# Scan stage of an eight-core kernel: C stored once per direction over 128 rows, skip terms shared with VectorE, experts' first loads after the scan

## The chip, the cores and the metric

One Trainium2 chip; the same program runs on all 8 of its cores, with no traffic between them. Each core has TensorE (PE), VectorE (DVE), ScalarE (ACT), GpSimd (POOL) and SyncE (SP), which here issues all DMAs. The metric is the device time in microseconds of the slowest core; lower is better.

## The reference

A bidirectional state-space layer, a post-layernorm, four layers of attention with a mixture of experts, and again a post-layernorm. Only the first is touched:

```python
zxBCdt = u @ in_proj_w.T
xBC = silu(dwconv(xBC_og, conv1d_w, conv1d_b))
# forward and flipped sequence, each with its own B, C, dt
def step(hstate, inp):
    dec_t, dt_t, x_t, B_t, C_t = inp
    hstate = hstate * dec_t[..., None, None] + einsum('bh,bhn,bhp->bhpn', dt_t, B_t, x_t)
    y = einsum('bhpn,bhn->bhp', hstate, C_t)
    return (hstate, y)
y = shift(scan_forward) + flip(shift(scan_backward))
y = y + repeat(x_og @ D_w.T + D_b, HEADDIM) * x_og        # the skip term
un = y * rstd * rms_w * silu(z)
return un @ outproj_w.T
x = layernorm(x + scan_layer(x)); x = layernorm(x + ffn(x))
```

Two sequences of 1024 tokens with 128 features; 4 heads of 64, state size 64, inner width 256. Four cores share a sequence.

## The kernel before

All tensors of the scan stage live in one large tile, `arena`, cut into views in a fixed order; the attention and expert stages cut the same tile anew. Order on each engine is the order of the code; engines meet at semaphores written by hand.

The stage runs like this. TensorE projects the input (L1608). VectorE convolves most columns tap by tap (L1169, L1174), TensorE the rest with diagonal matrices (L1629); ScalarE applies Silu (L897, L901). Features come in four blocks of 128 rows: two of x, one of B (block 2) and one of C (block 3). B and C hold the forward direction in rows 0 to 63 and the backward one in rows 64 to 127. C goes to `c_pad`, one column longer at each end, so that a shift by one token is an offset. GpSimd clears those two columns ahead, in its list of fills (L766); ScalarE and VectorE wait for the first 4 fills (`s_cstep`). Transposes (L1672) then make `xb`, x and B by token.

The scan is chunked: 8 tiles of 128 tokens, in 16 units `v`, even ones forward (`d` = 0) and odd ones backward (`d` = 1), `c = v // 2`. Per unit:

- `decays(v)` on TensorE: L1686 and L1688 build the exponents of the decay for four heads (512 columns), L1690 multiplies B with C, over the 64 rows of its direction, and raises `s_eg`.
- ScalarE: four exponentials (L958), `dec`. Then `skip` (L941), for v = 1 to 8: the skip term of the unit before, four activations that write `y`; `s_yi`.
- VectorE: `mix` = dec times the product (L1291). Then `combine(v - 1)`: add the own products to `y` (L1248; it waits for `s_yi` and `s_y`), scale the part from the state (L1254), in odd units form the new state (L1260), add (L1266).
- `products(v)` on TensorE: L1702, eight passes of 128 columns, waits for mix. In odd units L1709 makes the new state's input, with 64 output columns at a time. From c = 1 on L1714 multiplies C with the state, again over 64 rows, and raises `s_y`.
- GpSimd: scaled inputs (L826, L832) and the aged state (L842).

TensorE's order is decays(v), products(v - 1), decays(v + 1), and so on. A float32 matmul runs as two passes, so L1690 and L1714 are counted twice in the trace. From v = 11 on ScalarE also squares finished tiles (L949), and VectorE gates them (L1280). After the last unit come transposes (L1731), the out-projection (L1745; `s_so` counts its four parts), the sum and normalisation (L1320, L1306 to L1311) and layer 0.

SP's queue: inputs and tables, weights of the first two groups, then `load_down(0)` (1024 KB) and three `load_expert` (256 KB each) at once at the start. After these come, in the order of the slots of the layers, weights (`load_qkv`, L696) and the swaps of halves for the rotary embedding (L729), each behind a wait.

Of the kernel before, what the change touches and what calls it, by code (L numbers as in the profile page):

```python
# [10 lines left out]
ALU = mybir.AluOpType  # L11
# [304 lines left out]
def build(nc, u_tok, u_feat, w_in, conv_w, w_scan_out, rope, rope_own, mask_own, select_own, w_attn, w_o, w_layer,  # L316
          w_gate_up, w_down, out):
    with ExitStack() as ctx:
# [103 lines left out]
        SEQP = SEQ + 2 * PAD  # L422
        proj = cut(4, SEQP, new=True)
        xbT = cut(3, SEQ)
        c_pad = cut(SEQ + 2)
        xb = cut(NT, DI + P)
        gates = cut(NT, DI)
        unT = cut(2, SEQ)
# [19 lines left out]
        exp_t = cut(NCHUNK, SH)  # L448
        d_t = cut(NT, SH)
        exp_a = cut(2 * SH)  # L450
        assert at[0] <= SCAN_END, (at[0], SCAN_END)


        taps_of = unT.rearrange("p a b -> p (a b)")
# [76 lines left out]
        s_dd = sem("s_dd")  # L531
        s_skip = sem("s_skip")
        s_yi = sem("s_yi")
        s_xdt = sem("s_xdt")
        s_xw = sem("s_xw")
        s_aged = sem("s_aged")
# [79 lines left out]

        def c_cols(t, d):

            return c_pad[d * SN:(d + 1) * SN, t * P + 2 * d:t * P + 2 * d + P]

        def tiles_done(p):

# [55 lines left out]
        def _(sp):  # L678
# [33 lines left out]
            for i in range(2):  # L712
                load_qkv(i)
                load_wo(i)
                load_layer(i)
            load_down(0)
            for j in range(R_STAGE):
                load_expert(j)
# [42 lines left out]
        def _(pool):  # L761
# [9 lines left out]

            fill(proj[:, :, 0:PAD], 0.0)
            fill(proj[:, :, PAD + SEQ:SEQP], 0.0)
            fill(c_pad[:, 0:1], 0.0)
            fill(c_pad[:, SEQ + 1:SEQ + 2], 0.0)
            fill(ident[:, :], 0.0)
            fill(ident_b[:, :], 0.0)
            fill(causal_b[:, :], 0.0)
# [92 lines left out]
        def _(act):  # L871
            for j in CONV_ORDER:
                for c in range(NCH):
                    i = CONV_ORDER.index(j) * NCH + c

                    act.wait_ge(s_pj, i + 1)
                    if i == 0:

                        act.wait_ge(s_cstep, 4)
                    act.activation(proj[:, j, PAD + c * CW:PAD + (c + 1) * CW], bank(i % 4), ACT.Copy)\  # L880
                        .then_inc(s_pje, 1)

# [6 lines left out]
            def silu(part):  # L889
                j, col, n = part  # L890
                cols = slice(col, col + n)
                if part in conv_pe:

                    i = conv_pe.index(part)
                    act.wait_ge(s_cpe, i + 1)
                    dst = c_pad[:, 1 + col:1 + col + n] if j == 3 else xbT[:, j, cols]
                    ins = act.activation(dst, bank(4 + i)[:, 0:n], ACT.Silu, bias=cb[:, j:j + 1])  # L897
                else:

                    act.wait_ge(s_conv, conv_dve.index(part) + 1)  # L900
                    ins = act.activation(xbT[:, j, cols], xbT[:, j, cols], ACT.Silu)  # L901
                ins.then_inc(s_silu, 1)
# [49 lines left out]
            for v in range(NV):  # L952

                act.wait_ge(s_eg, v + 1)
                if v >= 2:
                    act.wait_ge(s_mix, v - 1)
                for h in range(SH):
                    ins = act.activation(dec[:, v % 2, h, :], bank(v % 2)[:, h * P:(h + 1) * P], ACT.Exp,  # L958
                                         bias=ncum[:, v, h:h + 1])
                ins.then_inc(s_dec, 1)  # L960
                if v == 1:

                    act.wait_ge(s_skip, 1)
                    act.wait_ge(s_trd, CT)
                if 1 <= v <= NT:
                    skip(scan_unit(v - 1)[2])
                if v > NT + 2 and v % 2 == 1:
                    tile_squares((v - NT - 3) // 2)
# [177 lines left out]
        def _(dve):  # L1146
# [7 lines left out]


            dve.wait_ge(s_in2, 48)
            dve.wait_ge(s_cstep, 4)
            taps = [0]

            def convolve(*parts):  # L1160
# [77 lines left out]
            def combine(v):  # L1238
                c, d, t = scan_unit(v)

                dve.wait_ge(s_y, v + 1)
                if v < NT:

                    dve.wait_ge(s_yi, v + 1)
                else:

                    dve.wait_ge(s_yr, NT)
                ins = dve.tensor_tensor(by_pairs(y[:, t, :]), by_pairs(y[:, t, :]), own_products(v), ALU.add)  # L1248
                if c:
                    vs[0] += 2  # L1250
                    ins.then_inc(s_vs, 1)

                    dve.wait_ge(s_yr, v - 1)
                    dve.tensor_tensor(heads(tmp[:, v % 2, :]), heads(bank(6 + d)[:, DI:2 * DI]),  # L1254
                                      exp_e[:, v, :].unsqueeze(2).to_broadcast([P, SH, SP]), ALU.mult).then_inc(s_vs, 1)
                if d and c < NCHUNK - 1:
                    if c:

                        dve.wait_ge(s_aged, c)
                        dve.tensor_tensor(state, aged[:, c % 2, :], bank(7)[:, 0:DI], ALU.add).then_inc(s_st, 1)  # L1260
                    else:
                        dve.tensor_copy(state, bank(7)[:, 0:DI]).then_inc(s_st, 1)
                if c:

                    dve.wait_ge(s_vs, vs[0])
                    ins = dve.tensor_tensor(y[:, t, :], y[:, t, :], tmp[:, v % 2, :], ALU.add)  # L1266
                ins.then_inc(s_yr, 1)
# [16 lines left out]
            for v in range(NV + 1):  # L1284
                if v < NV:
                    c, d, t = scan_unit(v)

                    dve.wait_ge(s_dec, v + 1)
                    if v >= 2:
                        dve.wait_ge(s_y, v - 1)  # L1290
                    dve.tensor_tensor(mix[:, v % 2], dec[:, v % 2],  # L1291
                                      bank(2 + v % 2)[:, 0:P].unsqueeze(1).to_broadcast([P, SH, P]), ALU.mult)\
                        .then_inc(s_mix, 1)
                if v >= 1:
                    combine(v - 1)

                if v > NT + 1 and v % 2 == 1:
                    tile_variances((v - NT - 3) // 2)
                if v > NT + 2 and v % 2 == 0:
                    gated((v - NT) // 2 - 2)  # L1300
# [297 lines left out]
        def _(pe):  # L1598
# [79 lines left out]

            def decays(v):
                c, d, t = scan_unit(v)  # L1680
                rows = slice(d * SN, (d + 1) * SN)
                if v >= 2:

                    pe.wait_ge(s_dec, v - 1)
                    pe.wait_ge(s_mix, v - 1)
                pe.matmul(bank(v % 2), unit_rows[:, v:v + 1].to_broadcast([P, P]),  # L1686
                          cum_heads.rearrange("p h t -> p (h t)"), start=True, stop=False)
                pe.matmul(bank(v % 2), ident_b[:, :], order_b[:, d, :].unsqueeze(1).to_broadcast([P, SH, P]),  # L1688
                          start=False, stop=True)
                pe.matmul(bank(2 + v % 2)[:, 0:P], xbT[rows, 2, t * P:(t + 1) * P], c_cols(t, d),  # L1690
                          start=True, stop=True).then_inc(s_eg, 1)

            def products(v):
# [17 lines left out]
                if c > 0:  # L1711

                    pe.wait_ge(s_st, c)
                    ins = pe.matmul(bank(6 + d)[:, DI:2 * DI], c_cols(t, d), state[d * SN:(d + 1) * SN, :],  # L1714
                                    start=True, stop=True)
                ins.then_inc(s_y, 1)

# [303 lines left out]
```

## Time and profile before

| | us |
|---|---|
| median of 3 runs | 1390.7 |
| lowest, highest | 1390.42, 1396.6 |
| the profiled execution | 1382.65 |
| its span, slowest core | 1380.9 |
| spans of the cores | 1374.0 to 1380.9 |
| TensorE busy | 1270.4 (92%) |
| ScalarE busy | 987.3 (71%) |
| VectorE busy | 937.1 (68%) |
| GpSimd busy | 122.2 (9%) |

Times in the rows are microseconds from the start of the span of core 2, the slowest. The span runs from the first to the last instruction; the execution's time has 1.75 us more around it. The scan's loop lies between 51 and 101 us, the first item of layer 0 at 121 us; everything else is the four layers. Matmuls are pipelined: a row's duration includes the time through the array, so what a matmul costs the next one is read from start to start.

### The profile page before, as it was taken

To read this page: it belongs to the slowest core of one execution; us is meant where nothing else is said; L and a number is where in the kernel's file an instruction comes from. 1 tells how busy PE (TensorE), PEld (TensorE's weight loads), DVE (VectorE), ACT (ScalarE), POOL (GpSimd) and SP (SyncE) were. 2 spreads that over 40 slices of the span, in tenths; PEclk is the share of its full clock that TensorE was granted. 3 is DMA by queue.
4 is the path that set the end of the run, shared out by engine and by line. 5 is a ranking of instruction groups with operands and counts; after the bars stand their busy time and mean duration, and the time that the engine had idled before them with its cause. 6 is when DMAs were issued, how large, how long until landed. Compare 5 with 4: busy or idle time off the path is not lost.

```text
span 1380.9 us, 25801 instructions; the slowest of 8 cores (1374.0 to 1380.9 us)
## 1 busy us (share of the span) xinstructions
PE 1270.4 (92%) x8579; PEld 980.8 (71%) x8579; DVE 937.1 (68%) x1925; ACT 987.3 (71%) x2466; POOL 122.2 (9%) x137
## 2 busy tenths in 40 slices
PE   7895889999999989999999999899999999988987
PEld 3653667777778866677777787667777778866766
DVE  6676888876644688887675367788876644657844
ACT  3653888878775678898787566888878765657854
POOL 2341000000002220000000022100000002220001
PEclk9996999999999999999999999999999999989998
DMA  5001121101001231110010013221101001121100
GB/s 180 2 0 35 48 57 45 26 20 30 13 18 43 68 95 45 45 45 22 18 28 7 28 54 90 64 53 43 26 21 24 24 13 43 52 72 39 43 13 28
DMA packets 36226, 55.89 MB, mean 40 GB/s; under 512 B 7808, under 2 KB 17024, under 8 KB 35584
## 3 DMA queue, kind: packets, MB, share of 16 engines
q1 hardware_dynamic: 36096, 54.23, 14.8%
q8 instruction: 72, 1.18, 0.4%
q14 instruction: 58, 0.48, 0.1%
HBM read 32.05 MB, written 0.13 MB: 23 GB/s over the span
## 4 chain that ended last, share of the span: by engine, by line
PE 65%; issue 14%; DVE 11%; ACT 6%; DMA 1%; SPq 1%; POOL 1%; ACTq 0%; DVEq 0%; POOLq 0%
PE ps_o L1892 13%; PE ps_t L1869 12%; PE ps_s L1846 8%; PE ps_s L1848 6%; PE ps_t L1927 5%; PE ps_s L1752 3%; PE ps_s L1753 3%; PE ps_s L1754 3%; PE ps_o L1810 3%; ACT arena L1059 2%; DVE arena L1174 2%; PE ps_s L1853 1%; PE ps_t L1702 1%; PE ps_o L1879 1%; DVE qs L1430 1%
## 5 line engine op out<-in xcount | busy, mean ns | idle before, releaser
L1437 DVE TENSOR_REDUCE negmax<-ps_s 128x1 f32<-128x1024 f32 (+7 forms) x416 | 316.9, 770 | 124.9 <-PE ps_s L1853 122.1
L1036 ACT ACTIVATE arena<-ps_t 128x512 f32<-128x512 f32 (+3 forms) x624 | 294.4, 516 | 122.2 <-PE ps_t L1869 121.5
L1059 ACT ACTIVATE arena<-ps_s,negmax 128x1024 f32<-128x1024 f32 (+7 forms) x416 | 322.2, 775 | 33.9 <-DVE negmax L1437 31.4
L1869 PE MATMUL ps_t<-ident,arena 128*128 128x128 f32 x1920 | 280.7, 274 | 8.2 <-ACT arena L1036 4.0
L1846 PE MATMUL ps_s<-k_hi,qs 128*128 128x512 f32 (+2 forms) x624 | 251.8, 404 | 15.3 <-ACT arena L1059 9.5
L1892 PE MATMUL ps_o<-arena 128*64 128x256 f32 x1920 | 230.2, 384 | 6.3 <-issue 6.2
L1869 PEld LDWEIGHTS ps_t<-ident,arena 128*128 128x128 f32 x1920 | 209.0, 141 | 14.7 <-issue 8.7
L1848 PE MATMUL ps_s<-k_lo,qs 128*128 128x512 f32 (+2 forms) x624 | 214.8, 351 | 0.0
L1892 PEld LDWEIGHTS ps_o<-arena 128*64 128x64 f32 x1920 | 132.0, 136 | 76.1 <-issue 22.9
L1846 PEld LDWEIGHTS ps_s<-k_hi,qs 128*128 128x128 f32 x624 | 118.4, 190 | 72.2 <-issue 54.9
L1473 DVE TENSOR_TENSOR arena<-arena,ps_s 128x512 f32<-128x512 f32 (+1 forms) x112 | 72.4, 647 | 97.3 <-ACT arena L1073 93.1
L1848 PEld LDWEIGHTS ps_s<-k_lo,qs 128*128 128x128 f32 x624 | 118.9, 191 | 12.2
L858 POOL TENSOR_TENSOR x<-x,arena 128x512 f32<-128x512 f32 x48 | 63.7, 1327 | 653.0 <-ACT arena L1087 653.0
L1073 ACT ACTIVATE arena<-ps_s 128x512 f32<-128x512 f32 (+1 forms) x112 | 63.3, 570 | 64.2 <-PE ps_s L1754 64.0
L1752 PE MATMUL ps_s<-h_hi,wg_hi 128*128 128x512 f32 (+1 forms) x224 | 93.0, 415 | 15.7 <-DVE wg_lo L1547 8.9
L1927 PEld LDWEIGHTS ps_t<-arena 128*128 128x128 f32 x832 | 101.5, 193 | 4.2 <-DVE arena L1473 0.2
L1927 PE MATMUL ps_t<-arena 128*128 128x128 f32 x832 | 102.9, 276 | 0.0
L1460 DVE TENSOR_TENSOR arena<-ps_o,r_out 128x256 f32<-128x256 f32 x104 | 43.9, 422 | 75.3 <-PE ps_o L1892 58.4
L1087 ACT ACTIVATE arena<-ps_t,comb 128x128 f32<-128x128 f32 x208 | 59.9, 368 | 48.5 <-PE ps_t L1927 48.5
L1059 ACT ACTIVATION_READ_ACCUMULATOR arena<-ps_s,negmax 128x1 f32 x416 | 93.3, 224 | 0.0
L1853 PE MATMUL ps_s<-causal_b,ident_b 128*128 128x128 bf16 x384 | 88.6, 231 | 0.0
L1753 PE MATMUL ps_s<-h_lo,wg_hi 128*128 128x512 f32 (+1 forms) x224 | 87.2, 389 | 0.0
(218 smaller groups left out, 1829.6 us busy)
## 6 DMA issues: line engine op xcount, KB each, us to landing
arena<-arena SPq DMA_DIRECT2D x328, 64.0 KB, 2.0
arena<-w_gate_up SPq DMA_DIRECT2D x56, 256.0 KB, 2.7
wqkv<-w_attn SPq DMA_DIRECT2D x28, 192.0 KB, 2.5
arena<-w_down SPq DMA_DIRECT2D x4, 1024.0 KB, 6.9
wo<-w_o SPq DMA_DIRECT2D x28, 128.0 KB, 2.1
wlay<-w_layer SPq DMA_DIRECT2D x4, 133.0 KB, 5.6
hT<-u_feat SPq DMA_DIRECT2D x2, 256.0 KB, 4.5
x<-u_tok SPq DMA_DIRECT2D x1, 512.0 KB, 6.8
```

Of the source, the lines that this page charges most:

```text
L1036: act.activation(prob_t[:, quad, p, hh, k0:k1, :], ps_t[:, ch % 2, 0:(k1 - k0) * P].rearrange("p (k n) -> p k n", n=P), ACT.Copy).then_inc ...
L1059: act.activation(prob[:, n % R_PROB, 0:w], scores_of(n, 0, w), ACT.Exp, bias=negmax[:, n % R_ROW:n % R_ROW + 1], accum_out=rowsum[:, n % R ...
L1437: dve.tensor_reduce(negmax[:, n % R_ROW:n % R_ROW + 1], scores_of(n, 0, UNITS[n][6] * P), AX.X, ALU.max, negate=True).then_inc(s_m, 1)
L1473: dve.tensor_tensor(a_t[:, yi % 2, fh, 0:n], sg[:, m % 2, 0:n], bank(m % 2 * 2 + 1)[:, 0:n], ALU.mult)\
L1752: pe.matmul(dst, w_hi, hi, start=True, stop=False)
L1753: pe.matmul(dst, w_hi, lo, start=False, stop=False)
L1846: pe.matmul(dst, q, k_hi[:, g, k0 * P:k0 * P + w], start=True, stop=False)
L1848: ins = pe.matmul(dst, q, k_lo[:, g, k0 * P:k0 * P + w], start=False, stop=not last)
L1853: ins = pe.matmul(scores_of(n, *cols), ident_b[:, :], mask[:, :], start=False, stop=True)
L1869: ins = pe.transpose(ps_t[:, ch % 2, k % CT * P:(k % CT + 1) * P], prob[:, n % R_PROB, k * P:(k + 1) * P], ident[:, :])
L1892: ins = pe.matmul(head_rows(j)[hh * HD:(hh + 1) * HD], v_all[:, kt, g * HD:(g + 1) * HD], prob_t[:, j % 2, :, hh, kt, :], start=(kt == 0), ...
L1927: ins = pe.matmul(bank(4 + yi % 2)[:, t * P:(t + 1) * P], a_t[:, yi % 2, fh, t * P:(t + 1) * P], wd[:, e, fh * P:(fh + 1) * P], start=(fh ...
```

## The change

C is stored twice as wide, one plane per direction; each plane has its 64 rows filled and the other 64 at zero. L1690 and L1714 then contract over all 128 rows, with the whole of B and the whole state against a plane of C. GpSimd clears all of `c_pad` in one fill (2 x 1026 columns) instead of two fills of one column, so the fills waited for are 3. The Silu of block 3 becomes two activations of 64 rows each, one into each plane. The views behind `c_pad` move up by 1026 columns, and the last of them now lie where `wd` and `w_stage`, the experts' weights, begin; so SP waits for the last part of the out-projection before it issues the four first loads of those. The skip term of forward tiles stays on ScalarE (v = 1, 3, 5, 7); that of backward tiles is one VectorE multiplication of 128x256 in the same turns, behind mix; combine waits for `s_yi` or `s_yd` accordingly. Lines move: L1686, L1688, L1690, L1702, L1709, L1714 become L1703, L1705, L1707, L1719, L1726, L1731; L941 and L958 become L948 and L965; L1248, L1260, L1266, L1291 become L1258, L1270, L1276, L1301, and the new multiplication is L1309.

```diff
-        c_pad = cut(SEQ + 2)
+        c_pad = cut(2, SEQ + 2)
...
-        assert at[0] <= SCAN_END, (at[0], SCAN_END)
+        assert at[0] <= ARENA, at[0]
...
-            return c_pad[d * SN:(d + 1) * SN, t * P + 2 * d:t * P + 2 * d + P]
+            return c_pad[:, d, t * P + 2 * d:t * P + 2 * d + P]
...
+            sp.wait_ge(s_so, NT // 2)
             load_down(0)
             for j in range(R_STAGE):
                 load_expert(j)
...
-            fill(c_pad[:, 0:1], 0.0)
-            fill(c_pad[:, SEQ + 1:SEQ + 2], 0.0)
+            fill(c_pad[:, :, :], 0.0)
...
-                    dst = c_pad[:, 1 + col:1 + col + n] if j == 3 else xbT[:, j, cols]
-                    ins = act.activation(dst, bank(4 + i)[:, 0:n], ACT.Silu, bias=cb[:, j:j + 1])
+                    if j == 3:
+                        for d in range(2):
+                            rows = slice(d * SN, (d + 1) * SN)
+                            ins = act.activation(c_pad[rows, d, 1 + col:1 + col + n], bank(4 + i)[rows, 0:n], ACT.Silu,
+                                                 bias=cb[rows, j:j + 1])
...
-                if 1 <= v <= NT:
+                if v <= NT and v % 2 == 1:
                     skip(scan_unit(v - 1)[2])
...
-                if v < NT:
-                    dve.wait_ge(s_yi, v + 1)
+                if v < NT and d == 0:
+                    dve.wait_ge(s_yi, c + 1)
+                elif v < NT:
+                    dve.wait_ge(s_yd, c + 1)
...
+                if v < NT and v % 2 == 1:
+                    dve.tensor_tensor(heads(y[:, scan_unit(v)[2], :]), heads(xb[:, scan_unit(v)[2], 0:DI]),
+                                      d_t[:, scan_unit(v)[2], :].unsqueeze(2).to_broadcast([P, SH, SP]), ALU.mult)\
+                        .then_inc(s_yd, 1)
...
-                pe.matmul(bank(2 + v % 2)[:, 0:P], xbT[rows, 2, t * P:(t + 1) * P], c_cols(t, d),
+                pe.matmul(bank(2 + v % 2)[:, 0:P], xbT[:, 2, t * P:(t + 1) * P], c_cols(t, d),
...
-                    ins = pe.matmul(bank(6 + d)[:, DI:2 * DI], c_cols(t, d), state[d * SN:(d + 1) * SN, :],
+                    ins = pe.matmul(bank(6 + d)[:, DI:2 * DI], c_cols(t, d), state,
```

TensorE's instructions keep their order and number. VectorE, turns 7 and 8 of the scan (L1291 is mix, the rows up to the next L1291 are combine of the unit before), first before, then changed:

```order
L1291 TENSOR_TENSOR arena<-arena,ps_s 128x512 [waits s_y,s_dec]
L1248 TENSOR_TENSOR arena<-arena,ps_t 128x256 [waits s_yi,s_y]
L1254 TENSOR_TENSOR hn<-ps_o,arena 128x256 [waits s_yr]
L1266 TENSOR_TENSOR arena<-arena,hn 128x256 [waits s_vs]
L1291 TENSOR_TENSOR arena<-arena,ps_s 128x512 [waits s_y,s_dec]
L1248 TENSOR_TENSOR arena<-arena,ps_t 128x256 [waits s_yi,s_y]
L1254 TENSOR_TENSOR hn<-ps_o,arena 128x256 [waits s_yr]
L1260 TENSOR_TENSOR arena<-arena,ps_o 128x256 [waits s_aged]
L1266 TENSOR_TENSOR arena<-arena,hn 128x256 [waits s_vs]
```

```order
L1301 TENSOR_TENSOR arena<-arena,ps_s 128x512 [waits s_y,s_dec]
L1309 TENSOR_TENSOR arena<-arena 128x256
L1258 TENSOR_TENSOR arena<-arena,ps_t 128x256 [waits s_yi,s_y]
L1264 TENSOR_TENSOR hn<-ps_o,arena 128x256 [waits s_yr]
L1276 TENSOR_TENSOR arena<-arena,hn 128x256 [waits s_vs]
L1301 TENSOR_TENSOR arena<-arena,ps_s 128x512 [waits s_y,s_dec]
L1258 TENSOR_TENSOR arena<-arena,ps_t 128x256 [waits s_yd,s_y]
L1264 TENSOR_TENSOR hn<-ps_o,arena 128x256 [waits s_yr]
L1270 TENSOR_TENSOR arena<-arena,ps_o 128x256 [waits s_aged]
L1276 TENSOR_TENSOR arena<-arena,hn 128x256 [waits s_vs]
```

The multiplication of the backward tile stands behind the odd turn's mix and ahead of combine; the backward combine no longer waits for ScalarE.

SP's queue at the end of the first loads and at the first swaps, before and changed:

```order
L703 DMA wlay<-w_layer 128x266
L710 DMA arena<-w_down 128x2048
L706 DMA arena<-w_gate_up 128x512 x3
L696 DMA wqkv<-w_attn 128x384 [waits s_qlo] x2
L729 DMA arena<-arena 32x512 [waits s_sf]
```

```order
L704 DMA wlay<-w_layer 128x266
L711 DMA arena<-w_down 128x2048 [waits s_so]
L707 DMA arena<-w_gate_up 128x512 x3
L697 DMA wqkv<-w_attn 128x384 [waits s_qlo] x2
L732 DMA arena<-arena 32x512 [waits s_sf]
```

The place is the same; the experts' loads have a wait of their own now, and everything below stands behind it.

## Rows read from the trace of the kernel before

**Rows 1.** Busy time by stretch: length, PE, PEld, DVE, ACT, POOL, clock, DMA, GB/s.
```profile
52.00:95.00 43.00, 42.12 (x223) 26.74 (x222) 27.90 (x60) 26.53 (x101) 20.37 (x28) 1.00 0.00 1
```

**Rows 2.** Timeline of TensorE, one pair: start, duration, line, operands.
```profile
64.40 0.50 PE L1686 MATMUL ps_s<-k_hi 128*128 128x512 f32 x1
64.74 0.39 PE L1688 MATMUL ps_s<-arena,ident_b 128*128 128x512 bf16 x1
65.06 0.49 PE L1690 MATMUL ps_s<-arena 64*128 64x128 f32 x2
65.48 1.16 PE L1702 MATMUL ps_t<-arena 128*128 128x128 f32 x8
66.57 0.70 PE L1714 MATMUL ps_o<-arena 64*128 64x256 f32 x2
67.19 0.49 PE L1686 MATMUL ps_s<-k_hi 128*128 128x512 f32 x1
...
69.35 0.65 PE L1709 MATMUL ps_o<-arena 128*64 128x256 f32 x4
69.94 0.70 PE L1714 MATMUL ps_o<-arena 64*128 64x256 f32 x2
70.56 0.50 PE L1686 MATMUL ps_s<-k_hi 128*128 128x512 f32 x1
```

**Rows 3.** Timeline of ScalarE and VectorE in the same pair.
```profile
65.59 1.14 ACT L958 ACTIVATE arena<-ps_s,arena 128x128 f32<-128x128 f32 x4 [1.29 <-PE ps_s L1690]
66.60 1.07 ACT L941 ACTIVATE arena<-arena 128x64 f32<-128x64 f32 x4
66.76 0.69 DVE L1291 TENSOR_TENSOR arena<-arena,ps_s 128x512 f32<-128x512 f32 x1 [0.83 <-ACT arena L958]
...
71.34 0.41 DVE L1260 TENSOR_TENSOR arena<-arena,ps_o 128x256 f32<-128x256 f32 x1
```

**Rows 4.** Timeline of VectorE and TensorE, last units.
```profile
90.48 1.59 DVE L1280 SCALAR_TENSOR_TENSOR arena<-arena,rstd 128x256 f32<-128x256 f32 x2
...
98.52 1.16 PE L1702 MATMUL ps_t<-arena 128*128 128x128 f32 x8 [0.46 <-DVE arena L1291]
```

**Rows 5.** Timeline of TensorE, 128-row matmuls behind each other, elsewhere.
```profile
36.67 3.62 PE L1652 MATMUL ps_s<-arena,hT 128*128 128x256 f32 x16
...
148.08 1.16 PE L1776 MATMUL ps_o<-x,select 128*128 128x128 f32 x8 [1.55 <-ACT arena L1017]
148.99 0.48 PE L1846 MATMUL ps_s<-k_hi,qs 128*128 128x512 f32 x1
149.31 0.40 PE L1848 MATMUL ps_s<-k_lo,qs 128*128 128x512 f32 x1
149.55 0.23 PE L1853 MATMUL ps_s<-causal_b,ident_b 128*128 128x128 bf16 x1
```

**Rows 6.** Timeline of VectorE, the longest L1266.
```profile
80.47 0.80 DVE L1266 TENSOR_TENSOR arena<-arena,hn 128x256 f32<-128x256 f32 x1
```

**Rows 7.** Timeline of GpSimd and ScalarE, start.
```profile
1.38 0.71 POOL L766 MEMSET arena<- 128x256 f32 x3
...
7.03 0.60 ACT L880 ACTIVATE arena<-ps_s 128x512 f32<-128x512 f32 x1 [4.65 <-PE ps_s L1608]
...
45.42 0.94 ACT L901 ACTIVATE arena<-arena 128x512 f32<-128x512 f32 x2 [3.21 <-DVE arena L1174]
```

**Rows 8.** SP's timeline; last, DMA issues to 150 us: KB each, us to landing.
```profile
14.05 1.71 SPq L706 DMA_DIRECT2D arena<-w_gate_up  x3
...
123.38 15.95 SPq L729 DMA_DIRECT2D arena<-arena  x16
...
arena<-w_down SPq DMA_DIRECT2D x1, 1024.0 KB, 8.9
```

**Rows 9.** Timeline of TensorE, and busy time of the stretch after (as rows 1).
```profile
103.28 1.16 PE L1745 MATMUL ps_s<-arena 128*128 128x128 f32 x8 [1.95 <-ACT arena L976]
...
104.00:105.00 1.00, 1.00 (x8) 1.00 (x8) 0.82 (x3) 0.00 (x0) 0.00 (x0) 0.66 0.00 0
```

More of the change, by code:

```diff
@@ L533, in build @@
         s_yi = sem("s_yi")
+        s_yd = sem("s_yd")
         s_xdt = sem("s_xdt")
@@ L877, in _ @@
                     if i == 0:
-                        act.wait_ge(s_cstep, 4)
+                        act.wait_ge(s_cstep, 3)
                     act.activation(proj[:, j, PAD + c * CW:PAD + (c + 1) * CW], bank(i % 4), ACT.Copy)\
@@ L895, in silu @@
                     act.wait_ge(s_cpe, i + 1)
-                    dst = c_pad[:, 1 + col:1 + col + n] if j == 3 else xbT[:, j, cols]
-                    ins = act.activation(dst, bank(4 + i)[:, 0:n], ACT.Silu, bias=cb[:, j:j + 1])
+                    if j == 3:
[3 more added lines that the diff above has]
+                                                 bias=cb[rows, j:j + 1])
+                    else:
+                        ins = act.activation(xbT[:, j, cols], bank(4 + i)[:, 0:n], ACT.Silu, bias=cb[:, j:j + 1])
                 else:
@@ L1156, in _ @@
             dve.wait_ge(s_in2, 48)
-            dve.wait_ge(s_cstep, 4)
+            dve.wait_ge(s_cstep, 3)
             taps = [0]
@@ L1293, in _ @@
                         .then_inc(s_mix, 1)
+                if v == 1:
+                    dve.wait_ge(s_skip, 1)
+                    dve.wait_ge(s_tra, CT)
+                if v < NT and v % 2 == 1:
+                    dve.tensor_tensor(heads(y[:, scan_unit(v)[2], :]), heads(xb[:, scan_unit(v)[2], 0:DI]),
+                                      d_t[:, scan_unit(v)[2], :].unsqueeze(2).to_broadcast([P, SH, SP]), ALU.mult)\
+                        .then_inc(s_yd, 1)
                 if v >= 1:
@@ L1680, in decays @@
                 c, d, t = scan_unit(v)
-                rows = slice(d * SN, (d + 1) * SN)
                 if v >= 2:
```

## The prediction

> **What bounds the kernel now.** The edits lie in the scan, so I read the scan and what follows it until the first layer runs. First the busy time by stretch: from 52 to 95 us TensorE is busy 42.1 of 43 us at full granted clock, VectorE 27.9, ScalarE 26.5, GpSimd 20.4 [rows 1]. Then the timeline of TensorE over one chunk, which is a pair of units, forward (even v) and backward (odd v): it repeats every 6.16 us (64.40 to 70.56) and every matmul starts where the one before leaves off [rows 2]. Then ScalarE and VectorE in the same pair: ScalarE stood idle for 1.29 us waiting for TensorE, VectorE for 0.83 waiting for ScalarE [rows 3]. So in the loop TensorE's own instructions set the time. From unit 12 on this ends: VectorE also carries the gating (L1280, 1.59 us for two), and TensorE waits 0.46 us for VectorE's L1291 [rows 4].
>
> **What padding C to 128 rows changes on TensorE.** Read start to start. For the 64-row forms: L1690, two passes of 128 columns, takes 0.42 us (65.06 to 65.48); L1714, two passes of 256 columns, 0.62 (66.57 to 67.19) [rows 2]. For 128-row matmuls following each other: L1776's eight passes plus the 512-column pass of L1846 take 1.23 us (148.08 to 149.31), and a 512-column pass alone is 0.24 (149.31 to 149.55), so eight passes and the first weight load are 0.99; L1652's sixteen passes of 256 columns take 3.62, 0.226 each [rows 5]. L1702, the same eight passes as L1776, takes 1.09 when a 64-row matmul follows. So leaving a row form costs 0.10 us. Entering one costs another 0.10: the first weight load isn't hidden, and a load of 128 columns takes about what a pass of 128 columns takes, (0.99 - 0.10)/8 = 0.11. L1690 agrees: 0.42 is two passes of 0.11 plus 0.10 for coming and 0.10 for going. So one change of form costs 0.19 to 0.20 us, for which nothing useful runs.
>
> The Trainium skill ("TensorEngine Tiling (Array Packing)", Key Properties) says that changing the tiling mode drains TensorE; by that rule and these rows the trace agrees, with about 0.1 us of drain and 0.1 us of uncovered load at each change.
>
> Per pair the changes of form that go: in the even unit L1702 to L1714, L1714 to L1686, L1688 to L1690, L1690 to L1702, so four; in the odd unit three, since L1709 stays in its own 64-column form, and entering and leaving that is kept. The new times: even unit L1702 0.89, L1714 0.45 (2 x 0.226), L1686 0.24, L1688 0.23, L1690 0.22, sum 2.03 (now 64.40 to 67.19, 2.79); odd unit 0.98 + 0.58 + 0.55 + 0.24 + 0.23 + 0.22 = 2.80 (now 3.37). A pair would take 4.83 instead of 6.16, 1.33 less, if TensorE alone set it.
>
> **What is late next.** It doesn't alone. The odd unit's chain: L1690 starts; its result reaches ScalarE 0.53 later (65.06 to 65.59), with the second pass 0.10 earlier now, 0.43; exponentials to the start of L1291 1.17 (65.59 to 66.76); L1291 0.69; to TensorE 0.05. Sum 2.34 [rows 2, 3]. Between the same two points TensorE has 2.25 us of work (L1690 0.22 and an even unit's 2.03). It had 3.21 before, so the chain hid; now TensorE waits 0.09 once per pair, and since nothing runs on it just before, its first load shows, 0.10. The pair is 5.02, a gain of 1.14. In the even unit TensorE has 3.0 us between the two, and the chain is hidden. State: L1260 ends 71.75 and L1714 of the next even unit needs it at 72.73 (66.57 + 6.16), a margin of 0.98 that shrinks by what the even unit loses ahead of L1714, to about 0.1. I take it as just enough; 0.1 to 0.2 per pair if not.
>
> Sum: unit 0, a pure chain, gains one drain and one load, 0.19. To unit 1: two changes, 0.38. To unit 3: six changes less the 0.19 wait, 0.95. Then four pairs to unit 11, 4 x 1.14 = 4.56. Total 6.1. From there VectorE sets the pace [rows 4] and carries the 6.1 to the end of the scan; its small waits for TensorE and ScalarE give 0.1 to 0.2 more. **Gain in the scan: 6.2 us.**
>
> **The skip term.** ScalarE loses 4 x 4 activations (1.07 us a tile, 66.60) at backward tiles; VectorE gets four multiplications of 128x256. No row has this one; nearest are L1260 with 0.41, one input from PSUM, and L1266 with both inputs in SBUF, at its longest 0.80 [rows 3, 6]. I take 0.42, bound 0.80. Either way VectorE has room: 4.0 us a pair now (27.9 / 43 x 6.16) and then 4.4 to 4.8 of 5.02. Queued behind it on VectorE is L1248 of the even unit, which waits for ScalarE's forward skip until about 67.7 anyway (66.60 + 1.07), while L1291 ends at 67.45: the new instruction fits into that gap but for 0.1 us. Nothing on TensorE waits for that sum within 2 us. Without the move ScalarE would have 4.4 us (2 x 1.14 and 2 x 1.07) in a pair of 5.02, so it too would mostly fit. Cost and gain 0.
>
> **Start.** GpSimd's one fill of 2052 columns in place of two small ones: three of 256 take 0.71 [rows 7], so by columns 2052 / 768 x 0.71 = 1.9 us at most, less where part of a short fill is fixed. Those three, nearly the last of the fills, then end at 2.09 + 1.9 = 4.0 us, ScalarE's first copy waits for TensorE until 7.03, so it costs 0; without that cover 1.9. The Silu of C's part becomes two of 64 rows, 0.6 more on ScalarE twice; ScalarE waits 3.21 us for VectorE's taps before 45.42, which hides the second, and likewise the first. 0.
>
> **Experts' first loads.** SP now waits for the last out-projection (about 110 us, then 104), then issues one of 1024 KB and three of 256 KB: 1.71 us of SP for the three and 0.57 for the fourth by them, 2.3 [rows 8]. Behind them on SP stand load_qkv(2), which waits for weights split after the normalisation, and the swaps of the first items (123.38, so 117.2). SP is free at about 106.3. The bytes: 8.9 us for the 1024 KB when they compete with everything at the start, and 768 KB more by the same rate 6.7, so 104 + 15.6 = 119.6 at the slow end; if the 8.9 is mostly the queue ahead, half that, 112. The swaps at 117.2 could then meet the end of it: 0 at one end, 2.4 us at the other. I take 0, since nothing stands ahead of these loads now, as it did at 13.5. The experts themselves run over 100 us later.
>
> **Rivals.** (a) *All of it counts*: the chain in the odd unit is shorter than I add up, and the tail too. Fifty-three changes of form go (32 at L1690, 14 at even L1714, 7 at odd ones), x 0.19 = 10.1 us: 1380.6. Against it: VectorE's load from unit 12 on. (b) *Padding is neutral*: a 64-row pass takes as long as a 128-row one, and the 0.2 us belong to what is read or to the semaphores, not to the form. Then nothing goes: 1390.7. Against it: L1686 and L1688 are long too (0.34 and 0.32 against 0.24) though nothing in them is of 64 rows. The Trainium skill ("TensorE: Matmul & The Clock Gate", "Why this matters for your kernels") says a single matmul of few rows takes as long as one of 128, and advises separate row groups rather than padding; taken alone that gives this rival. (c) *Loads in the way*: 2.4 of the 6.2 are lost: 1386.9. (d) *The clock falls in the scan*: at 104 us the granted clock goes to the lower level, 1.2 GHz, right after TensorE stood idle for 1.95 us, waiting for ScalarE [rows 9]. The new pauses from unit 12 on could bring this forward. Two pairs at half clock cost 2 x 4.8 = 9.6 us instead of nothing: 9.6 - 6.2 = 3.4 slower, 1394.1. It decides if the fall comes before unit 13. Against it: the pause of 0.46 us before 98.52 [rows 4] is of the size of the new ones, and the fall came only after the 1.95.
>
> **Numbers.** The profiled execution was 1382.65 us, 1.75 more than its span of 1380.9, and lies 8.05 under the median of 1390.7. The sum is made in the trace; I carry the 6.2 us over to the median: 1390.7 - 6.2 = **1384.5**. Everything behind the scan hangs on it and moves with it. Chances: my sum, within 5 to 7.5 us, 0.64; (a) 0.08; (b) 0.10; (c) 0.10; (d) 0.08. The range takes (a) at one end and (b) at the other, 1380.6 to 1390.7. Within 0.5% (6.95 us), about what a measurement of this kernel tells from no change, is where most of my own sum lies; about a third of it, and (a), is beyond: faster 0.33, same 0.63, slower 0.04.
>
> **What would show it.** In the changed kernel L1707 (was L1690) should start 0.22 and not 0.42 before what follows, L1731 (was L1714) take 0.45 after an even unit, and L1719 stand at 0.89; the pair from unit 3 to 11 should be 5.0 us, with one wait of TensorE for VectorE's L1301. If the pair is 6.1, (b) holds; if 4.8, the chain was mis-added; if over 5.2, the state's margin is gone. VectorE's L1309 should stand at 0.42 to 0.80 with L1258 no later. SP's swaps should be issued 6 us earlier than 123.38; if they land later than 2 us after issue, (c). The granted clock should stay full until the out-projection; if not, (d).

## The result and the profile after

The changed kernel took 1382.0 us (median of 10 runs, 1374.1 to 1515.07), the kernel before in the same session 1397.1 (median of 10). The ratio is 0.9899, 95% interval 0.9867 to 0.9931: faster by 1.0%. The forecast was 1384.5, a ratio of 0.9955 to the 1390.7 it started from. The time is inside the range given, but the gain of 15.1 us is over twice the 6.2 forecast, and the case "within 0.5%", which had most of the chance, is not what came. That 1382.0 lies so near 1384.5 is in part luck: the three runs the forecast started from had a median 6.4 us below that of the ten. In some executions of either kernel the cores of one die run at a lower clock and take up to some 140 us more (1515.07 is one); the ratios, and the "undisturbed" runs below, leave these out.

The text below shows that the working in the trace held to 0.3 us, and that the step from the trace to the median is where the rest came in. A part of that rest stays without a cause.

The profiled execution is 1380.4 us, its slowest core 1378.6. One view has to be read ahead of all others: span and mean granted clock of each core.

```profile
core 2: 1370.4 us, clock 0.975
...
core 6: 1377.6 us, clock 0.959
core 7: 1378.6 us, clock 0.959
```

Cores 6 and 7 had a lower clock than the rest. Which stretch it was is in the busy time by stretch of core 7 (columns as in [rows 1]: length, PE, PEld, DVE, ACT, POOL, clock, DMA share, GB/s):

```profile
50.00:51.00 1.00, 0.31 (x2) 0.02 (x1) 0.56 (x1) 0.98 (x2) 0.92 (x3) 0.57 0.00 0
51.00:52.00 1.00, 0.99 (x5) 0.78 (x5) 0.00 (x0) 0.50 (x1) 0.82 (x1) 0.81 0.00 0
...
190.00:195.00 5.00, 5.00 (x33) 3.44 (x31) 4.02 (x9) 4.26 (x15) 0.00 (x0) 0.81 0.16 40
...
200.00:205.00 5.00, 4.62 (x34) 3.33 (x33) 3.67 (x10) 4.54 (x12) 0.00 (x0) 1.00 0.19 61
```

The granted clock of these cores goes to 0.81 at 40 us, stands there through the whole scan and is back at full at 200 us. Inside that stretch it is 0.50 at times (44 to 51 and 112 to 140 us on core 7, among others), much as on the other cores, so about 122 of the 160 us are at 0.81. The profile of before had no such core (means 0.973 to 0.976). So what answers to [rows 1 to 4] must come from a core at full clock; core 2 again. I first read its chunk on TensorE, two units, start to start:

```profile
65.13 1.16 PE L1719 MATMUL ps_t<-arena 128*128 128x128 f32 x8
...
67.80 0.38 PE L1707 MATMUL ps_s<-arena 128*128 128x128 f32 x2
68.02 1.06 PE L1719 MATMUL ps_t<-arena 128*128 128x128 f32 x8
68.92 0.60 PE L1731 MATMUL ps_o<-arena 128*128 128x256 f32 x2
...
69.59 0.39 PE L1705 MATMUL ps_s<-arena,ident_b 128*128 128x512 bf16 x1
69.82 0.38 PE L1707 MATMUL ps_s<-arena 128*128 128x128 f32 x2
70.14 1.16 PE L1719 MATMUL ps_t<-arena 128*128 128x128 f32 x8
```

From 65.13 to 70.14 is 5.01 us, where [rows 2] had 6.16. The forecast was 5.02. L1707 holds TensorE for 0.22 us in the even unit (67.80 to 68.02; 0.42 in [rows 2]) and L1719 for 0.90. L1731 and the L1703 behind it together take 0.67 (68.92 to 69.59). In the odd unit L1719 starts 0.32 after L1707 (69.82 to 70.14), 0.10 more than in the even one, and its record is 0.10 longer. That is the small wait for mix and the weight load that shows behind it.

Now VectorE and ScalarE of the same core, for the moved skip term and for the wait:

```profile
64.39 0.69 DVE L1301 TENSOR_TENSOR arena<-arena,ps_s 128x512 f32<-128x512 f32 x1 [0.44 <-ACT arena L965]
65.00 0.86 DVE L1309 TENSOR_TENSOR arena<-arena 128x256 f32<-128x256 f32 x1
65.78 0.41 DVE L1258 TENSOR_TENSOR arena<-arena,ps_t 128x256 f32<-128x256 f32 x1
...
75.79 1.22 DVE L1276 TENSOR_TENSOR arena<-arena,hn 128x256 f32<-128x256 f32 x1
```

```profile
64.23 1.07 ACT L948 ACTIVATE arena<-arena 128x64 f32<-128x64 f32 x4
```

VectorE's wait for ScalarE ahead of mix fell from 0.83 [rows 3] to 0.44. L1309 took 0.86 and not the 0.42 I chose. ScalarE's forward skip ends at 65.30, so for want of L1309 VectorE would have stood there until then; the instruction costs combine 0.48 us (65.78), and nothing on TensorE asks for it. The two-input operation on `arena` tiles is the one whose time wanders here: L1276 took 1.22 at its longest.

The tail of the scan, TensorE:

```profile
86.16 1.16 PE L1719 MATMUL ps_t<-arena 128*128 128x128 f32 x8 [0.93 <-DVE arena L1301]
...
91.78 1.16 PE L1719 MATMUL ps_t<-arena 128*128 128x128 f32 x8 [1.24 <-DVE arena L1301]
```

The 0.46 us at 98.52 in [rows 4] have become 0.93 and 1.24. From the 12th unit to the 16th (start of L1719 to start of L1719) the time is 11.63 us, where before it was 11.78: as forecast, VectorE with its gating sets the pace there and gives little back. Its first pair takes 6.00 us, its second 5.63. Last, SP's queue and the landing times:

```profile
103.03 0.33 SPq L711 DMA_DIRECT2D arena<-w_down  x1
...
116.72 8.50 SPq L732 DMA_DIRECT2D arena<-arena  x12
```

```profile
arena<-arena SPq DMA_DIRECT2D x28, 64.0 KB, 2.0
arena<-w_down SPq DMA_DIRECT2D x1, 1024.0 KB, 6.5
```

The four loads go out from 103.03 to 106.8 us, the swaps at 116.72 (123.38 in [rows 8]), and land 2.0 us after issue. The 1024 KB were there at 109.5.

**Unit by unit.** On core 2 of both kernels, counted from the first decay matmul (51.53 before, 51.10 after) by the start of L1702 or L1719 in each unit: unit 0 gained 0.19, up to unit 1 another 0.29, to unit 3 another 1.06, the four pairs to unit 11 another 4.61, and from there to the last L1714 or L1731 0.35. Sum 6.50: the scan took 48.40 us and takes 41.90 (to the start of the last pass of L1714 or L1731). On the other cores at full clock it is 48.36 to 48.37 before (49.94 on two, whose granted clock fell to 0.50 for some 3 us from 53 or 54 us on) and 41.91 to 41.93 after.

### The profile page after: what moved, and what is told of

It is laid out like the page before. It is cut to its first block, busy times and chain, and to the rows that moved or that the text cites. A ratio compares the mean times of both kernels' runs of the same rounds, so it can differ in the third digit from the quotient of the medians.

```text
span 1378.6 us, 25791 instructions; the slowest of 8 cores (1368.4 to 1378.6 us)
## 1 busy us (share of the span) xinstructions
PE 1274.8 (92%) x8579; PEld 989.9 (72%) x8579; DVE 938.3 (68%) x1929; ACT 985.0 (71%) x2452; POOL 124.0 (9%) x136
## 4 chain that ended last, share of the span: by engine, by line
PE 66%; issue 14%; DVE 11%; ACT 6%; DMA 1%; SPq 1%; POOL 1%; ACTq 0%; DVEq 0%; POOLq 0%
PE ps_o L1909 13%; PE ps_t L1886 12%; PE ps_s L1863 8%; PE ps_s L1865 6%; PE ps_t L1944 4%; PE ps_s L1769 3%; PE ps_o L1827 3%; PE ps_s L1771 3%; PE ps_s L1770 3%; ACT arena L1066 2%; DVE arena L1181 2%; PE ps_s L1870 2%; PE ps_o L1896 1%; PE ps_t L1719 1%; DMA arena<-arena 1%
## 5 line engine op out<-in xcount | busy, mean ns | idle before, releaser
L1771 PE MATMUL ps_s<-h_hi,wg_lo 128*128 128x512 f32 (+1 forms) x224 | 86.8, 388 | 0.0
```

Source lines behind the costliest of these rows:

```text
L1771: return pe.matmul(dst, w_lo, hi, start=False, stop=True)
```

## The experiments

Eleven sets of runs were made on three chips, each beside the kernel before. Since the total is the slowest of eight cores and single cores differ in clock, two numbers are given: the ratio of times, and marks in the trace on cores at full clock. "Pair" is the mean from unit 3 to 11; "scan" is from the first decay matmul to the start of the last state matmul's last pass.

**One part alone.** Three kernels take the change apart. The skip term's move alone, on the kernel before:

```diff
-                if 1 <= v <= NT:
+                if v <= NT and v % 2 == 1:
                     skip(scan_unit(v - 1)[2])
...
+                if v < NT and v % 2 == 1:
+                    dve.tensor_tensor(heads(y[:, scan_unit(v)[2], :]), ...).then_inc(s_yd, 1)
```

> The kernel before with backward skip terms on VectorE and nothing else. Theory: TensorE sets the pair, so it stays 6.16 us and the time that of before, within 1 us. Rival: ScalarE or VectorE had some part in the 6.16, then 5.9 to 6.1.

Pair 6.153 to 6.160, scan 48.36 to 48.42 (49.88 on core 7, again with a granted clock of 0.50 from 54 us on), ratio 1.0011 (0.998 to 1.0043). The move gives nothing and costs nothing.

The experts' loads alone, on the kernel before:

```diff
+            sp.wait_ge(s_so, NT // 2)
             load_down(0)
```

> The kernel before with SP waiting for the out-projection before the experts' first four loads, and nothing else. Theory: no effect on the scan and none behind it, since the bytes have landed before the first swaps: start of the first scores of layer 0, counted from the end of the scan, as in before; time within 1 us. Rival (c) of the prediction: the swaps meet the loads, 2 us or more later there.

Scan 48.37 to 48.41 (49.85 to 49.91 on three cores with such a fall of the clock); from the end of the scan to the first scores of layer 0 36.7 to 38.5 us, within what the kernel before shows in its two profiles (36.8 to 39.5); ratio 0.9979 (0.9952 to 1.0005). Its landing times, core 1:

```profile
arena<-arena SPq DMA_DIRECT2D x24, 64.0 KB, 2.0
arena<-w_down SPq DMA_DIRECT2D x1, 1024.0 KB, 6.6
```

The swaps land 2.0 us after issue. So the wait costs nothing that these runs can tell, and rival (c) is out.

The padding without the skip's move (the changed kernel with all skip terms on ScalarE), and the changed kernel again:

> C padded and loads late, but all eight skip terms on ScalarE as before. Theory: the skip's move gives nothing, since ScalarE needs 4 x 1.1 us in a pair of 5.0: pair 5.0 to 5.1 us, time within 1 us of the changed kernel. Rival: ScalarE's skip after the even unit's exponentials delays the next exponentials, which the odd unit's chain can't spare: pair 5.4 us or more, 2 us slower than the changed kernel.

> The changed kernel once more, to compare core by core. In the first traces the cores whose granted clock stayed at full came to 1371.3 us (median of die 0) against 1377.5 before, 6.2 less, which is the sum of the prediction; the medians of the runs differ by more. Theory A: the change is worth 6 to 7 us on a core whose clock isn't cut, and what the medians show beyond that comes from stretches at 0.81 of the full clock, about 150 us long, that the runs of the kernel before have more often. Then kernels before and changed differ by 6 to 7 us core by core at a mean clock of 0.973 to 0.978. Rival B: the change gives more than that by itself, 10 us or more on every core, from something outside the scan.

Without the move: pair 5.01, scan 41.92, ratio 0.9912 (0.9872 to 0.9952). The changed kernel: pair 5.01, scan 41.92, ratio 0.9928 (0.9902 to 0.9954). The two are the same, so the padding is the whole gain of the scan, and ScalarE could have kept its skip terms.

**Which of the two padded matmuls.** Of the seven changes of row form that go per pair, four stand around the product of B and C (in and out, twice) and three around the state's matmul. Two kernels pad one of them only; the diff is of the first, the second has the same edit at L1707.

```diff
+        def c_half(t, d):
+            return c_pad[d * SN:(d + 1) * SN, d, t * P + 2 * d:t * P + 2 * d + P]
...
-                    ins = pe.matmul(bank(6 + d)[:, DI:2 * DI], c_cols(t, d), state,
+                    ins = pe.matmul(bank(6 + d)[:, DI:2 * DI], c_half(t, d), state[d * SN:(d + 1) * SN, :],
```

> The changed kernel with the state's matmul (L1731) over its 64 rows again and only B times C (L1707) over 128. Theory, each change of row form costs 0.19 us: four of seven go per pair, 6.16 - 0.76 = 5.40 us, and TensorE has 2.6 us of work beside the odd unit's chain of 2.34, so no wait. Rival, the cost hangs on the number of 64-row matmuls and not on the changes between forms: 2 of 4 go per pair, 6.16 - 0.66 = 5.50.

> The other half: L1731 over 128 rows, L1707 over 64. Theory: three changes go per pair (two in the even unit, one in the odd), 6.16 - 0.57 = 5.59 us. Rival, by matmuls: 5.50. Both halves together would be 4.83 if TensorE alone set it, and the changed kernel has 5.01: the difference is the wait for VectorE.

Product only: pair 5.385 to 5.388, scan 43.77, ratio 0.9886 (0.9814 to 0.9958). State only: pair 5.587, scan 45.38; with two undisturbed runs it has no ratio. Rows of TensorE, an even unit of the first (core 1; L1711 is the product, L1735 the state's):

```profile
66.81 0.38 PE L1711 MATMUL ps_s<-arena 128*128 128x128 f32 x2
67.03 1.06 PE L1723 MATMUL ps_t<-arena 128*128 128x128 f32 x8
...
68.60 0.70 PE L1735 MATMUL ps_o<-arena 64*128 64x256 f32 x2
69.22 0.50 PE L1707 MATMUL ps_s<-k_hi 128*128 128x512 f32 x1
```

and of the second (core 0), where the same lines have changed places:

```profile
68.01 0.48 PE L1711 MATMUL ps_s<-arena 64*128 64x128 f32 x2
68.42 1.16 PE L1723 MATMUL ps_t<-arena 128*128 128x128 f32 x8
```

The 128-row product costs 0.22 (66.81 to 67.03), the 64-row one 0.41; the 64-row state matmul still costs 0.62 with its neighbour. Each part gives what its changes of form are worth, 0.77 for four and 0.57 for three. By the rival, a price per 64-row matmul, both would have stood at 5.50: it is out.

**What holds the pair at 5.01.** The odd unit's chain should hold it there, above the 4.83 of TensorE alone. In this kernel ScalarE leaves out the fourth head's exponential in odd units, so that the chain is shorter and that head's decays are those of an older unit:

```diff
-                for h in range(SH):
+                for h in range(SH - v % 2):
                     ins = act.activation(dec[:, v % 2, h, :], ...
```

> The changed kernel with three instead of four exponentials in backward units: the fourth head's decay there is left out, so dec holds the older unit's. It shortens the chain B times C, exponentials, mix by 0.25 us in the odd unit. Theory: TensorE's wait and its uncovered load (0.19 us per pair) go, pair 4.83 us, start of unit 11 about 0.9 us earlier against unit 1. Rival: the 5.01 are TensorE's own, then it stays.

The mean pair was 4.93, between the two, on the two cores at full clock (ratio 0.9842, 0.9787 to 0.9897). TensorE's rows (core 6) show why the mean misleads:

```profile
57.91 1.06 PE L1719 MATMUL ps_t<-arena 128*128 128x128 f32 x8
58.80 0.60 PE L1731 MATMUL ps_o<-arena 128*128 128x256 f32 x2
...
62.71 1.06 PE L1719 MATMUL ps_t<-arena 128*128 128x128 f32 x8
...
67.52 1.14 PE L1719 MATMUL ps_t<-arena 128*128 128x128 f32 x8
68.50 0.70 PE L1731 MATMUL ps_o<-arena 128*128 128x256 f32 x2
```

From 57.91 to 62.71 a pair takes 4.80, without any wait: the chain was the whole difference. The four pairs from unit 3 on take 4.81, 4.99, 5.13 and 4.80. In the two long ones VectorE falls behind, and L1731 in the even unit waits for the state: 0.98 after L1719 starts (67.52 to 68.50) where 58.80 is 0.89 after 57.91. On VectorE it is above all one long instruction, which runs beside GpSimd's work, that pushes the state back:

```profile
65.67 1.18 DVE L1276 TENSOR_TENSOR arena<-arena,hn 128x256 f32<-128x256 f32 x1
66.78 0.67 DVE L1301 TENSOR_TENSOR arena<-arena,ps_s 128x512 f32<-128x512 f32 x1
...
68.04 0.40 DVE L1270 TENSOR_TENSOR arena<-arena,ps_o 128x256 f32<-128x256 f32 x1
```

```profile
65.53 1.04 POOL L834 TENSOR_TENSOR arena<-arena 128x512 f32<-128x512 f32 x1
```

So the state's margin, which the prediction put at 0.1 us, is real and thin: it holds at 5.01 and breaks at 4.80.

**What VectorE's gating costs at the end.** The gates of the first two pairs of tiles leave turns 12 and 14 and stand at the end of turns 15 and 16; that of the third moves from turn 16 to behind the loop:

```diff
-                if v > NT + 2 and v % 2 == 0:
-                    gated((v - NT) // 2 - 2)
+                if v >= NV - 1:
+                    gated(v - NV + 1)
             tile_variances(NT // 2 - 1)
+            gated(NT // 2 - 2)
             gated(NT // 2 - 1)
```

> The changed kernel with the gating of the first two pairs of tiles moved behind units 14 and 15 on VectorE instead of 11 and 13. Theory: VectorE's 1.6 and 1.2 us of gating make TensorE wait 0.93 and 1.24 us before units 13 and 15; these waits go, the last L1731 starts about 2 us earlier, but VectorE then has the gating to do ahead of the last pairs: 0.5 to 1.5 us gained in all. Rival: gating behind the scan is fully on the path, 1 us or more lost.

From unit 11 to 15 10.02 us, just two pairs of 5.01, instead of 11.63; scan 40.31. From the scan's end to the first sum after the out-projection it is 4.83, where the changed kernel has 4.62 on the cores that keep the full clock there, and up to 5.13 on those whose clock falls to 0.50 at 95 to 100 us. The wait of 0.93 at 86.16 is gone, the one of 1.24 is 0.62, and behind the scan TensorE now waits 0.39 for the gating (core 2):

```profile
90.57 1.16 PE L1720 MATMUL ps_t<-arena 128*128 128x128 f32 x8 [0.62 <-DVE arena L1301]
...
92.55 0.66 PE L1749 MATMUL ps_s<-ident,arena 128*128 128x128 f32 x4 [0.39 <-DVE arena L1290]
```

So 1.6 us go in the loop and 0.2 come back behind it, at equal clock. Its ratio to the kernel before was 0.9849 (0.9778 to 0.992), so it ran once more beside the changed kernel:

> The late gating again, beside the changed kernel on one chip. Theory: the 1.6 us that left units 11 to 15 in the first run are kept but for 0.2, so the cores at full clock end 1.4 us before those of the changed kernel (about 1368.4 against 1369.9 to 1371), and the ratio to the kernel before is 0.001 below that of the changed kernel. Rival: the gates now stand between the last combine and the transposes of the out-projection, and what left the loop comes back there: spans within 0.3 us of the changed kernel's.

> The changed kernel, a third set of runs, as the partner of the late gating. If the sum of the prediction is the whole effect, the cores at full clock stand 6.2 us below those of the kernel before (1377.2 on two chips so far, so 1371.0), and the ratio is 0.9955. If something beside the scan is gained as well, the full-clock cores differ by 8 us or more. If the larger gain between the medians comes from the cores at a lower clock, the full-clock cores differ by 6 to 7 us, and the medians by more or by less from chip to chip.

Late gating: median 1382.6 us, ratio 0.9864 (0.9812 to 0.9917). Changed kernel: 1386.9, 0.9893 (0.9836 to 0.995). The marks repeat to 0.02 us; the cores at full clock end at a median of 1369.4 (22 spans) against 1370.0 (16), 0.6 apart, which is between the 1.4 expected and the 0.3 of the rival. The 1.4 us stand in the trace up to the first sum, but neither the spans nor the totals, whose intervals overlap, show them.

**Why the medians differ by more than the scan.** 6.5 us of 1390 is 0.47%; the ratios say 0.7 to 1.1%. The kernel before, profiled again:

> The kernel before, one more profile, to see whether its slowest core too has a long stretch at 0.81 of the clock. If the lower clock in the changed kernel's first profile (cores 6 and 7, about 51 to 200 us) is a thing of the change, the kernel before shows none, and its pair of units is 6.16 us on all 8 cores. If it comes to either kernel, some cores here show a pair of about 7.0 us (6.16 times 5.71 / 5.01) or a stretch at 0.81 elsewhere.

Six of its eight cores had the low clock. Busy time by stretch, core 7, then TensorE over two units:

```profile
51.00:52.00 1.00, 1.00 (x4) 0.55 (x4) 0.00 (x0) 0.73 (x1) 0.92 (x2) 0.81 0.00 0
...
200.00:205.00 5.00, 5.00 (x39) 3.44 (x37) 4.11 (x11) 4.34 (x16) 0.00 (x0) 1.00 0.18 44
```

```profile
63.02 1.35 PE L1702 MATMUL ps_t<-arena 128*128 128x128 f32 x8
...
66.96 1.35 PE L1702 MATMUL ps_t<-arena 128*128 128x128 f32 x8
68.25 0.81 PE L1714 MATMUL ps_o<-arena 64*128 64x256 f32 x2
...
70.23 1.35 PE L1702 MATMUL ps_t<-arena 128*128 128x128 f32 x8
```

The stretch has the same ends as the one in the changed kernel's profile, 40 and 200 us, and the same shorter falls to 0.50 inside: it comes to either kernel. But it costs them different amounts. Before, the pair goes from 6.15 to 7.21 (63.02 to 70.23; 7.23 on other cores) and the scan from 48.37 to 55.8. Core 7 of the changed kernel at the same clock:

```profile
64.52 1.24 PE L1719 MATMUL ps_t<-arena 128*128 128x128 f32 x8
65.58 0.70 PE L1731 MATMUL ps_o<-arena 128*128 128x256 f32 x2
...
66.92 1.24 PE L1719 MATMUL ps_t<-arena 128*128 128x128 f32 x8
...
69.96 0.44 PE L1707 MATMUL ps_s<-arena 128*128 128x128 f32 x2
70.22 1.24 PE L1719 MATMUL ps_t<-arena 128*128 128x128 f32 x8
```

Its pair is 5.70 (64.52 to 70.22) and its scan 46.80. At the lower clock the change is worth 1.5 us a pair and 9.0 us in the scan (55.8 - 46.8), not 1.14 and 6.5. Two things add up. The changes of form cost more, 1.51 us for the seven, 0.22 each (L1702 to L1714, for one, is 1.29, 66.96 to 68.25, against 1.06, 64.52 to 65.58). And TensorE is now slow enough to hide the chain: L1719 follows L1707 by 0.26 in the odd unit (69.96 to 70.22), with no wait before it. Low-clock cores of three experiments bear both out. The product alone padded has a pair of 6.36 and the state alone one of 6.57, so 0.86 and 0.65 gained, which here do add up to the 1.51 of both together. And the kernel without the fourth exponential has 5.71 there, as the changed kernel does: with the chain hidden, cutting it gives nothing.

The spans on the third chip point the same way, with a smaller difference. The cores with a mean clock of 0.97 and above had a median of 1377.2 us before (14 spans) and 1370.0 after (16), 7.2 less; the others 1387.8 (50) and 1379.4 (24), 8.4 less. And the slowest of eight cores is one of the others in every one of 57 undisturbed runs of the old scan and in 24 of 28 with the new one.

But not every stretch at 0.81 lies over the scan. Core 4 of the late gating, on the second chip, and core 1 of the changed kernel on the first:

```profile
495.00:650.00 155.00, 151.14 (x951) 113.45 (x950) 117.80 (x248) 122.66 (x336) 3.86 (x4) 0.81 0.16 42
```

```profile
52.00:92.00 40.00, 36.82 (x238) 27.50 (x236) 32.89 (x71) 24.45 (x93) 21.02 (x28) 1.00 0.00 1
475.00:500.00 25.00, 24.94 (x132) 22.20 (x132) 23.03 (x34) 17.07 (x41) 5.71 (x4) 0.81 0.35 92
```

On the first chip all profiles, of the old scan and of the new, have 0.81 only in stretches of at most 27 us, most of them behind 425 us, and every scan ran at full clock with a pair of 6.15 or 5.01. There the change is worth 6.5 in the scan on every core. Cores at 0.97 and above went from 1377.1 (88 spans) to 1369.9 (31), 7.2 less, the others from 1382.2 (112) to 1374.8 (33), 7.4 less, and yet the ratio is 0.9928. The 9.0 explains nothing on that chip. Core by core the gain is just above the 6 to 7 us that were expected, and the rival of 10 us or more on every core is out.

A second effect is small. In the five profiles with a 64-row product (the kernel before twice, the two single parts without padding, and the padded state alone), 8 of 40 cores have a fall of the granted clock to 0.50 for 3 to 4 us from 53 to 55 us on, in the scan's first units. None of the 64 cores with the padded product has it. The fall costs 1.2 to 1.6 us. Core 3 of the kernel before, where eight passes that take 1.16 elsewhere take 2.06:

```profile
53.38 2.06 PE L1702 MATMUL ps_t<-arena 128*128 128x128 f32 x8 [0.88 <-DVE arena L1291]
```

In the mean over the cores that is 0.3 us, an estimate from these 8 of 40. Why the padded product escapes it isn't shown.

## Why the prediction was right, and where it was not

**Price of a change of row form**, 0.19 to 0.20 us: held. The halves of the padding gave 0.77 a pair for the product (6.155 to 5.386) and 0.57 for the state (6.155 to 5.587), so 0.19 each for 4 and for 3 changes. That their sum, 1.34, is more than the 1.14 of both together is the chain again. The Trainium skill ("TensorEngine Tiling (Array Packing)", Key Properties) says that a change of tiling mode drains TensorE; these runs agree with it, at 0.19 us per change. How much of that is drain and how much the load that isn't hidden they don't separate.

**The chain in the odd unit** (0.09 of wait and 0.10 of load): held. 5.01 measured for 5.02; and 4.80 with the chain cut, for 4.83, in the two pairs where VectorE keeps up.

**Sum to unit 11**: 0.19, 0.38, 0.95 and 4.56 were forecast, 0.19, 0.29, 1.06 and 4.61 came. The tail's "0.1 to 0.2" was 0.35. 6.2 was forecast for the scan, 6.50 came.

**The skip term**: the net of 0 held, the size did not. I took 0.42 and bounded it by 0.80; it took 0.86 in the pair shown, above the bound. Nothing waits for it, so the error cost nothing, which the kernel without the move shows. It should have been priced by the nearest row with both inputs in SBUF, not by the one with an input in PSUM.

**Start, experts' loads**: 0 held for both. GpSimd's first three fills, the large one among them, took 1.89 us, where 1.9 was put as the most. The swaps went out 6.7 us earlier and landed after the same 2.0 us; the first decay matmul stands at 49.6 to 51.6 us before and 49.8 to 51.5 after.

**Rivals.** (a), all of it counts, fell at the chain and at VectorE's gating (by the code it was 54 changes and not 53, as unit 15 has no L1709). (b), padding is neutral: fell with the first pair. The row on a single matmul of few rows in the Trainium skill ("TensorE: Matmul & The Clock Gate", Why this matters for your kernels) isn't contradicted: taking off the 0.20 for the two changes around it, L1690's two passes cost 0.22 here, as L1707's do. It is the change to and from the neighbours that costs. (c) fell with the loads alone. (d), clock falls in the scan: on the cores without a stretch at 0.81 the granted clock stayed at 1.00 to the end of the scan (93.0 us on core 2, where it fell to 0.50 at 97) in spite of waits of 0.93 and 1.24.

**The step that failed** is "the sum is made in the trace; I carry the 6.2 us over to the median". The trace of before had no core at 0.81, and its execution was the shortest seen, 8.05 us under the median. I noted that distance, and treated it as a constant that the change leaves alone. It is not. On the second and third chip, and in the changed kernel's first profile, many cores have a stretch from 40 to 200 us with 0.81 of the clock and the whole scan inside, and there the change is worth 9.0. With 9.0 the forecast from 1390.7 would have been 1381.7 (ratio 0.9935), still just above the upper edge of the measured interval, and "faster by over 0.5%" would have had most of the chance. So this is a part of what the step missed, and on the first chip no part of it.

**What stays open.** The medians of the first comparison differ by 15 us and the ratios reach 0.989, more than 9.0 explains; and on the first chip they reach 0.993 where the scan gives 6.5. Even cores at full clock gain 7.2, not 6.5. In 12 of the 57 runs of the old scan the slowest core had a mean clock of 0.953 or less and a span of about 1400 us; in the 28 of the new one this came once, at 1389 us. The share of cores at 0.97 and above was 22% in the kernel before and 40% in the changed one on the third chip, but 44% and 48% on the first of the experiments' chips. It hangs on the chip, too: on the first, such a core is in 1 of 41 undisturbed runs of the old scan. On the other two it is in 11 of 16, and in 1 of 22 of the kernels that pad one or both matmuls. Runs without it lie at 1389.9 to 1394.0 before and 1381.0 to 1386.9 after on the third chip, so over half of the difference of the medians there goes with such cores, and it is likely that the change makes them rarer. No core of about 1400 us was in a profile, so where it loses the time, and why the padding should matter to it, isn't shown.

## What to carry to other kernels

- Count the changes of row form between neighbouring matmuls on TensorE, not the rows. A contraction over 64 rows among others of 128 cost two changes of 0.19 us each; zeros in the other 64 rows cost SBUF space and one fill, and took the changes away.
- When TensorE's share of a loop shrinks, add up the loop's dependence chain between the same two points before booking the gain. Here 0.19 of 1.33 us a pair went to it, and the next gain stood elsewhere, in the VectorE work that came too early (1.6 us of the scan by moving two gates).
- Where the metric is the slowest core, look where that core has its lower clock in several profiles, and price a change at the clock of the stretch that it touches. A profile that lies well under the median (8.05 us here) is a sign that it doesn't show the core that counts.

## What was not expected of the hardware

- A granted clock of 0.81, between the levels of 1.2 and 2.4 GHz, from 40 to 200 us on some cores (but for falls to 0.50), in both kernels, with both ends alike. Other cores of the same execution, of the same die too (cores 4 and 5 beside 6 and 7 in the changed kernel's first profile), ran the same instructions at 1.00 meanwhile.
- At 0.81 the time of a TensorE-bound loop does not grow by 1 / 0.81 = 1.23. The old pair grew by 1.17 and the new one by 1.14, the latter because at full clock it still held 0.19 us of the chain: from the 4.80 without the chain it is 1.19. Eight passes of 128 columns and a change of form grew from 1.09 to 1.29.
- VectorE's two-input operations on 128x256 took 0.41 us in most records, and 0.86 (L1309) to 1.22 (L1276) in some, when GpSimd was at work on the same memory (65.67 to 66.85 on VectorE beside 65.53 to 66.57 on GpSimd). L1309 in the first pair, with GpSimd at rest, took 0.42. That the one causes the other wasn't tried.
